# Feed-forward pieces of a fused attention and FFN kernel placed behind the second scores of a key step, three key steps per hidden pair, and VectorE's eviction ahead of its last reading

## What was changed

All net pieces of a key step stand together behind its second scores (`late_pieces`), none in step 0 of an odd unit, and ahead of the values only one low piece in the second step of each hidden pair (`early_piece`). A hidden pair takes three steps (from steps 1, 4, 7, 12; in the first unit 3, 6, 9, 12): two full pieces and the second low one of phase 0; the other low one ahead of the values, two full ones of phase 1; its two low ones. The projection takes steps 10 and 11, the second layer steps 1 to 12 with two full or four low pieces each. TensorE waits for its own last piece only where the phase changes. On VectorE the eviction goes ahead of the reading of the last hidden pair, and the addition of the projection ahead of the tests of the sums.

```diff
@@ -71,8 +71,8 @@
 X_GROW, Y_GROW, W_GROW = 8.0, 4.0, 64.0
 WF1_LIMIT, BF_LIMIT, GAMMA_LIMIT, BETA_LIMIT = 0.2 * W_GROW, 5.0, 2.5, 1.5
 B1_LIMIT, W1_LIMIT, W2_LIMIT = 10.0, 0.45 * W_GROW, 900.0 * W_GROW
-HIDDEN_AT, FIRST_HIDDEN_AT, PROJECTION_AT, BEFORE_PROJECTION = [0, 7, 14, 26], [5, 12, 19, 26], 21, 6
-OUT_AT, OUT_PIECES = 1, 3 * HB // 2
+HIDDEN_KTS, FIRST_HIDDEN_KTS, PROJECTION_KT, BEFORE_PROJECTION = [1, 4, 7, 12], [3, 6, 9, 12], 10, 6
+OUT_KT, OUT_KTS = 1, 3 * HB // 4
 RING, AHEAD = 6, 3
 NORM_UNITS, Y_UNITS = [3, 5, 7, 9], {11: 0, 13: 1, 15: 2}
 SUM_ROW, FIRST_COLUMN = [DK, DK - 1], [0, -DK]
@@ -1183,7 +1183,7 @@
                         if n > 0:
                             evict(b, n - 1)
                         if n % 2:
-                            hidden_split(b, i, HB // 2 - 1)
+                            hidden_pair(b, i, HB // 2 - 1)
                         if n % 2 == 0:
                             if n > 0:
                                 second_sums()
@@ -1196,9 +1196,8 @@
                                 attended(b, n - 1)
                             hidden_pair(b, i, 2)
                             if n > 0:
+                                add_projection(b, n - 1)
                                 check_sums(b, n - 1)
-                                add_projection(b, n - 1)
-                            hidden_read(b, i, HB // 2 - 1)
                         else:
                             first_sums()
                             if next_norm and n in NORM_UNITS:
@@ -1314,7 +1313,7 @@
                     a, g, c_ = PAIRED_UNITS[n]
                     if t == 0 and phase == 0:
                         projection_free(b, n)
-                    else:
+                    elif t == 0:
                         turns.taken()
                     for r in range(2):
                         z = r ^ phase
@@ -1344,7 +1343,7 @@
                     tok = slice(HALF_TOK * i, HALF_TOK * (i + 1))
                     if phase == 0 and pieces[0] == (0, 0):
                         hidden_free(b, i, d)
-                    else:
+                    elif phase == 1 and pieces[0] == (0, 0):
                         turns.taken()
                     for low, f in pieces:
                         for r in range(2):
@@ -1579,25 +1578,33 @@
                                                start=(kt == 0), stop=(kt == TILES - 1), skip_group_check=True)
                         mm.then_inc(pv_done, 1)
 
-                    def side_piece(unit, half):
+                    def early_piece(unit, kt):
+
+                        if unit % 2 == 0:
+                            for d, at in enumerate(HIDDEN_KTS if unit else FIRST_HIDDEN_KTS):
+                                if kt == at + 1:
+                                    hidden_part(b, unit // 2, d, 0, [(1, 0)], False)
+
+                    def late_pieces(unit, kt):
 
                         i = unit // 2
                         if unit % 2:
-                            phase, k = divmod(half - OUT_AT, OUT_PIECES)
+                            phase, k = divmod(kt - OUT_KT, OUT_KTS)
                             if phase in (0, 1):
-                                pieces = [(0, k)] if k < HB else [(1, 2 * (k - HB)), (1, 2 * (k - HB) + 1)]
-                                second_out_part(b, i, phase, pieces, k == OUT_PIECES - 1)
+                                full = HB // 2
+                                pieces = [(0, 2 * k), (0, 2 * k + 1)] if k < full else [(1, 4 * (k - full) + m) for m in range(4)]
+                                second_out_part(b, i, phase, pieces, k == OUT_KTS - 1)
                             return
-                        for d, at in enumerate(HIDDEN_AT if unit else FIRST_HIDDEN_AT):
-                            if d < HB // 2 - 1 and at <= half < at + 6:
-                                phase, k = divmod(half - at, 3)
-                                hidden_part(b, i, d, phase, ([(0, 0)], [(0, 1)], [(1, 0), (1, 1)])[k], k == 2)
-                            if d == HB // 2 - 1 and at <= half < at + 4:
-                                phase, k = divmod(half - at, 2)
-                                hidden_part(b, i, d, phase, [(0, k), (1, k)], k == 1)
-                        if unit > 0 and PROJECTION_AT <= half < PROJECTION_AT + 4:
-                            phase, t = divmod(half - PROJECTION_AT, 2)
-                            projection_part(b, unit - 1, t, phase)
+                        for d, at in enumerate(HIDDEN_KTS if unit else FIRST_HIDDEN_KTS):
+                            if kt == at:
+                                hidden_part(b, i, d, 0, [(0, 0), (0, 1), (1, 1)], False)
+                            elif kt == at + 1:
+                                hidden_part(b, i, d, 1, [(0, 0), (0, 1)], False)
+                            elif kt == at + 2:
+                                hidden_part(b, i, d, 1, [(1, 0), (1, 1)], True)
+                        if unit > 0 and PROJECTION_KT <= kt < PROJECTION_KT + 2:
+                            for t in range(2):
+                                projection_part(b, unit - 1, t, kt - PROJECTION_KT)
 
                     for n in range(AHEAD):
                         scores(n)
@@ -1606,14 +1613,14 @@
                             n = STEPS * unit + 2 * kt
                             if n + AHEAD < UNITS2 * STEPS:
                                 scores(n + AHEAD)
-                            side_piece(unit, 2 * kt)
                             if kt > 0:
+                                early_piece(unit, kt)
                                 values(unit, kt)
                             if n + AHEAD + 1 < UNITS2 * STEPS:
                                 scores(n + AHEAD + 1)
                             if kt == 0:
                                 values(unit, kt)
-                            side_piece(unit, 2 * kt + 1)
+                            late_pieces(unit, kt)
 
                 def transpose_y(b, cc, bank):
                     n = CHUNKS * b + cc
```

## What the kernel has to compute

```python
def attn(x):
    xh = x[:, :, :128]
    x1 = layernorm(xh + mha(xh, wq1, ...), g1, be1)
    xs = holt(x, 0.1, 0.1)
    x2 = layernorm(xs[:, :, :128] + mha(xs[:, :, :128], wq2, ...), g2, be2)
    y = concatenate([x1, x2], -1)
    return layernorm(y + relu(y @ w_ff1.T + b_ff1) @ w_ff2.T + b_ff2, g_ff, be_ff)
def ffn(x):
    return relu(x @ W1 + b1) @ W2 + b2
out = x + attn(xn) + ffn(xn)
```

## Baseline

| | |
|---|---|
| median of 3 runs | 2572.09 us |
| profiled execution | 2583.91 us, span 2582.3 us, granted clock 0.987 |
| TensorE busy | 2408.9 us, 93% of the span |
| ScalarE busy | 2210.1 us, 86% |
| VectorE busy | 1502.8 us, 58% |
| line 765 (exponentials) | 2048 of 1030 ns, 1313.0 + 664.4 us busy |
| line 1560 (scores), line 1577 (values) | 838.5 us; 720.7 + 357.2 us |
| lines 1359, 1385 (full pieces), 1356 (hidden, low) | 207.6, 207.6, 115.3 us |

### Its profile

The page is one execution under the profiler, slowest core; times in us unless marked ns, Lnnn a source line. Parts: engine busy times, 40 slices in busy tenths (PEclk is TensorE's granted clock), DMA queues, the critical chain, the costliest instruction groups (busy, mean ns, idle before and its releaser), DMA issues.

```text
span 2582.3 us, 118010 instructions
## 1 busy us (share of the span) xinstructions
PE 2408.9 (93%) x54529; PEld 1077.3 (42%) x54529; DVE 1502.8 (58%) x3315; ACT 2210.1 (86%) x2419; POOL 381.8 (15%) x375
## 2 busy tenths in 40 slices
PE   6899999999999999999999999999999999999995
PEld 4333333346633333334653333333565333333354
DVE  5355555567745555554774555555676555555576
ACT  5899999976499999996569999999657999999952
POOL 1100110003410020000440002000063001100043
PEclk9899999999999999998999999999999999999998
DMA  8100210006110030000620003000151001100001
GB/s 221 51 20 24 47 38 12 8 7 126 50 44 20 20 61 12 12 8 6 136 65 20 20 20 61 12 12 8 42 107 51 12 12 34 39 12 12 7 30 43
DMA packets 49878, 99.25 MB, mean 38 GB/s; under 512 B 7888, under 2 KB 32464, under 8 KB 48992
## 3 DMA queue, kind: packets, MB, share of 16 engines
q1 hardware_dynamic: 42880, 76.92, 10.9%
q0 software_dynamic: 6496, 14.69, 3.3%
HBM read 57.45 MB, written 34.08 MB: 35 GB/s over the span
## 4 chain that ended last, share of the span: by engine, by line
ACT 43%; PE 37%; issue 9%; DVE 9%; POOL 1%; DMA 1%; SPq 0%; DVEq 0%; ACTq 0%; POOLq 0%
ACT p_sb L765 28%; ACT area L765 13%; PE slot L1577 11%; PE slot L1560 6%; PE slot L1646 6%; PE slot L1662 5%; PE slot L1359 2%; PE slot L1462 2%; DVE hid_one L934 1%; PE slot L1356 1%; POOL p_sb L639 1%; PE slot L1385 1%; PE slot L1471 1%; DVE hid_parts L946 1%; DVE den L914 1%
## 5 line engine op out<-in xcount | busy, mean ns | idle before, releaser
L765 ACT ACTIVATE p_sb<-slot 128x1024 f32<-128x1024 f32 x1368 | 1313.0, 1030 | 69.0 <-PE slot L1560 59.0
L1560 PE MATMUL slot<-q_st,k_st 50*32 50x512 f16 x16384 | 838.5, 383 | 103.8 <-ACT p_sb L765 62.6
L1577 PE MATMUL slot<-p_sb,v_sb 64*32 64x512 f32 x10944 | 720.7, 592 | 2.4 <-ACT p_sb L765 2.2
L765 ACT ACTIVATE area<-slot 128x1024 f32<-128x1024 f32 x680 | 664.4, 1030 | 15.9 <-PE slot L1560 14.9
L1560 PEld LDWEIGHTS slot<-q_st,k_st 50*32 50x32 f16 x16384 | 232.9, 89 | 879.1 <-ACT p_sb L765 558.5
L1577 PE MATMUL slot<-area,v_sb 64*32 64x512 f32 x5440 | 357.2, 588 | 0.1
L934 DVE TENSOR_REDUCE hid_one<-slot 128x256 f32<-128x512 f32 x256 | 164.8, 686 | 280.2 <-PE slot L1356 280.2
L958 DVE SCALAR_TENSOR_TENSOR second<-slot,second 128x256 f32<-128x256 f32 x64 | 26.9, 421 | 441.0 <-PE slot L1382 441.0
L1359 PE MATMUL slot<-xt_parts,w_parts 64*32 64x512 f16 x4096 | 207.6, 380 | 2.5
L1385 PE MATMUL slot<-w_parts,hid_parts 64*32 64x512 f16 x4096 | 207.6, 378 | 1.8 <-issue 1.8
L1577 PEld LDWEIGHTS slot<-p_sb,v_sb 64*32 64x32 f32 x10944 | 182.6, 106 | 42.1 <-ACT p_sb L765 5.9
(11 more groups left out here) (127 smaller groups left out, 2359.3 us busy)
## 6 DMA issues: line engine op xcount, KB each, us to landing
part_dram<-p_sb SPq DMA_DIRECT2D x16, 1024.0 KB, 4.2
xn<-x SPq DMA_DIRECT2D x16, 512.0 KB, 4.4
second<-x SPq DMA_DIRECT2D x32, 256.0 KB, 3.0
ffn_dram<-second SPq DMA_DIRECT2D x32, 256.0 KB, 2.0
area<-ffn_dram SPq DMA_DIRECT2D x16, 512.0 KB, 5.1
out<-area SPq DMA_DIRECT2D x15, 512.0 KB, 3.4
k_st<-part_dram SPq DMA_DIRECT2D x24, 256.0 KB, 11.9
k_st<-part_dram POOLq DMA_DIRECT2D x48, 128.0 KB, 3.5
```

The lines of the kernel that those rows point to most:

```text
L765: act.activation(ring[n % RING], slot[n % 2][:, :], ACT.Exp, scale=0.25 / GROW ** 2).then_inc(exp_done, 1)
L1560: mm = pe.matmul(slot[n % 2][ROW * j:ROW * (j + 1), r * CHUNK:(r + 1) * CHUNK], k_st[rows_, pair, at:at + ROW], q_st[rows_, pair, c_ * CHU ...
L1577: mm = pe.matmul(o_banks[ROW * j:ROW * (j + 1), r * CHUNK:(r + 1) * CHUNK], v_flat[rows_of(r), a, kt, at:at + ROW], ring[n % RING][rows_of ...
```

## A guess before measuring

ScalarE's exponentials were taken to bound attention, floor 29.18 us a unit. Odd units gain 1.10 us 32 times, even 1.36 us 28 times, first units 2.7 us: 76 us off 2572.09 gives 2496 us, range 2478 to 2522.

## Timing with the edit

Run time went down by 2.9%.

The changed kernel takes 2499.25 us (median of 4 runs, 2495.88 to 2500.59) against 2572.93 us (4 runs, 2571.61 to 2576.33) for the kernel before: ratio 0.971, 95% interval 0.9693 to 0.9727. That is 73.7 us faster; 76 us and 2496 us were forecast.

A forecast was written before the change was run, and what follows sets the result against it.

The forecast's parts named there:

- The gap: TensorE idle 0.52 us behind second scores; two full or four low pieces fit in 0.44, saving odd steps 0.60 us.
- Start of a unit: No piece in step 0: stall of 0.57 us (odd) or 0.62 (even) falls to 0.07, gaining 0.50 or 0.55.
- Even units: Hidden pairs over three steps: the steps gain 0.81 us, with the start's 0.55 making 1.36 a unit.
- The 0.12 us a pair: Loss left per hidden pair in even units from the overfull step and hand-over, middle of 0.03 to 0.22 us.
- the hand-over: VectorE reads a hidden pair for 1.29 us before the next pair's piece, which starts 0.08 us late.
- The eviction: VectorE evicts ahead of the last pair's reading in odd units: counted as zero, 0.05 us at best.
- The cover named for it: Odd unit: the reading ends about 1 us before the first output piece, in step 1, needs the bank.
- The order of tests and addition: VectorE's tests of the sums behind the projection's addition free the bank three instructions earlier; counted as nothing.
- The waits: TensorE's waits between pieces of one phase go; no separate term in the sum.
- the third case: Rival: back-to-back full pieces wait for each other's sums, 0.23 us more each, 2580 us; chance 0.03.
- The second case: Rival: VectorE's hand-over is late for each pair, even units gain only their start, 2521 us; chance 0.12.
- the fourth: Rival: a lower granted clock in the steps without pieces; chance 0.02.

The follow-up runs named there:

- the run with odd units alone: Changed kernel with the pieces of even units back in their old places, odd units and VectorE's order as changed: 2527.0 us, ratio 0.9822.
- the run with the waits: Changed kernel with a wait for the piece before ahead of every piece, two low ones still counting as one: 2700.6 us, ratio 1.0482.

## Review

### Why the prediction held

**The gap.** The 0.52 us behind the second scores took two full pieces of 0.43 us together; odd units gained 30.35 − 29.29 = 1.06 us, forecast 1.10. Of these 0.47 are the start's and 0.59 the steps', forecast 0.50 and 0.60. The run with odd units alone shows it by itself.

**Start of a unit.** Forecast were 0.07 us left of 0.57 and 0.62. Odd units kept 0.10, even ones 0.19. This term was too large for even units, by some 0.12 us each: it took the exponential that the second scores of step 0 wait for at its length in the kernel before, and that one is longer now (below, under what was not expected).

**Even units.** The gain was 31.09 − 29.78 = 1.31 us, forecast 1.36. The 0.12 us a pair came out as 0.12 in the pair shown, and for the reasons named. TensorE in order of time, the second scores around the first step of a first pair, then a second pair's first piece behind its second scores:

```profile
255.30 0.41 PE L1559 MATMUL slot<-q_st,k_st 50*32 50x512 f16 x8
...
257.25 0.41 PE L1559 MATMUL slot<-q_st,k_st 50*32 50x512 f16 x8
...
260.80 0.40 PE L1559 MATMUL slot<-q_st,k_st 50*32 50x512 f16 x8
261.09 0.62 PE L1358 MATMUL slot<-xt_parts,w_parts 64*32 64x512 f16 x16
```

The overfull step puts 1.95 us between second scores where two exponentials take 1.82, and the hand-over (VectorE reads the first pair from 259.74 for 1.29 us) makes the second pair's piece start 0.29 us behind its scores and not 0.22: 0.07 late, forecast 0.08.

The sum, 32 × 1.06 + 28 × 1.31, is 70.6 us. A batch's first unit went from 30.23 to 29.50 us where no other stall held it, four times 0.73: 2.9 us, forecast 2.7. That makes 73.5 of the 73.7 measured.

**The eviction.** Counted at nothing, and nothing it is in the changed kernel. The cover named for it is real: VectorE's reading starts at 223.86 and takes 1.29 us, and the first piece starts at 226.13, 0.98 us after its end, forecast about 1. With the first piece in step 0 the reading costs 0.32 us a unit.

**The order of tests and addition** is the step of the forecast that failed. It was counted at nothing, because the next pair is due a step after the projection. Undone it costs 30 us, and alone on the kernel before it brings 8. The waits of the kernel before had shown it: TensorE's weight loads for the fourth pair waited 28 times for the addition, 10.8 us in all.

```profile
PEld slot L1359 <- DVE resid L927: 10.8, 28, 0.4
```

It belonged among the terms: some 8 of the 38 us given to the even units are its own. Of the 1.31 us that an even unit gained, 0.43 are the start's and 0.88 the rest's; 0.28 of these are the order's, so some 0.60 are left for the pieces, forecast 0.81. That the sum still came out is luck in this part: the forecast took this wait for a cost of the pieces' place, and the change, which holds both parts, removed both.

**The waits** got no price in the forecast. Alone they are worth 4 us by the units and 10 by the time. Their real part is the third case: it did not come about for pieces without waits, which do follow in 0.22 us. What a wait would do was priced too low, at 0.23 us a piece and 2580 us in all; the run with the waits has 0.29 us and 2700.6, since low pieces wait as well: there four of them keep TensorE 0.73 us, from 2372.28 to the next scores at 2373.01.

**The second case** did not come about: a pair starts 0.07 us late, not more. Nor did the fourth, a lower granted clock in the steps without pieces. The 0.02 given to it was the author's estimate; no run shows such a fall. The granted clock was 1.00 in these steps, from 252.70 to 258.00 in the kernel before and from 247.80 to 254.00 in the changed kernel, where TensorE waits 0.34 and 0.51 us at a time (ahead of the scores at 252.21 and 253.13). Over the whole profiled execution its mean was 0.991, against the 0.987 in the table of the kernel before.

### What to carry to other kernels

Where two engines alternate through two buffers, find the place in the loop at which the second engine has nothing it is waited for, measure that gap between starts (0.52 us here), and put whole groups of side work there. What stood ahead of the waited-for work did cost: with it moved into the gap the steps of an odd unit took 0.59 us less, though TensorE had been idle later (before, 0.45 us from the piece at 234.68 to the next scores at 235.13, of which a piece needs 0.22). Count what lies between two successive waited-for instructions, on either side of anything else: a low piece on either side of the first scores gave 29.78 us. And see that the members of a group follow each other without waits of their own (two full pieces took 0.43 us so, 0.72 with a wait), and that the engine that hands the buffer over does so first and its own tests later (the other order cost 1.08 us a unit).

### Not expected of the hardware

The exponentials of line 765 read 1030 ns on average before and 1078 ns after in the larger group, though they start hardly further apart: four from 250.11 to 253.77 take 3.66 us, 0.915 each, against 0.912 before. In the changed kernel they grew longer behind a stall, and overlapped more: 1.02 us for the one at 226.38, where the stall ends, 1.10 for the one at 233.64, eight exponentials later, and 1.14 at the start of the even unit below; why stays open. Scores wait for an exponential's end, so this takes from the room of the scores. It is what makes the rest at the start of even units larger than in odd ones. The exponential that the second scores of step 0 wait for, and those scores, in the odd unit and then in the even one:

```profile
222.63 1.06 ACT L765 ACTIVATE p_sb<-slot 128x1024 f32<-128x1024 f32 x1
223.74 0.41 PE L1559 MATMUL slot<-q_st,k_st 50*32 50x512 f16 x8 [0.51 <-ACT p_sb L765]
...
192.88 1.14 ACT L765 ACTIVATE area<-slot 128x1024 f32<-128x1024 f32 x1
194.07 0.41 PE L1559 MATMUL slot<-q_st,k_st 50*32 50x512 f16 x8 [0.51 <-ACT area L765]
```

The exponential that ends the stall starts at 226.38 and at 196.71, 2.64 us behind these scores in both units. What differs is the exponential ahead of them, 1.06 us in the odd unit and 1.14 in the even one, and so the four from it to the end of the stall take 3.75 and 3.83 us. Before, in the odd unit of the earlier trace rows, it was 1.03 us, the length that the forecast built in.

A full piece that waits for the full piece before started 0.49 us after that one's start with scores between them in the rows below, and 0.50 us with nothing between them in the run with all waits. TensorE in order of time, in the kernel before:

```profile
231.09 0.40 PE L1385 MATMUL slot<-w_parts,hid_parts 64*32 64x512 f16 x8
231.31 0.40 PE L1560 MATMUL slot<-q_st,k_st 50*32 50x512 f16 x8
231.58 0.41 PE L1385 MATMUL slot<-w_parts,hid_parts 64*32 64x512 f16 x8
...
232.67 0.40 PE L1560 MATMUL slot<-q_st,k_st 50*32 50x512 f16 x8
232.89 0.40 PE L1385 MATMUL slot<-w_parts,hid_parts 64*32 64x512 f16 x8
```

The piece at 231.58 starts 0.49 us after the one at 231.09 and 0.27 behind the scores between them. The piece at 232.89, whose predecessor started 1.31 us earlier, stands 0.22 behind its scores, as the values of the earlier trace rows stand 0.23 behind theirs: no cost of this wait shows. In the run with all waits two pieces back to back take 0.72 us, which is 0.50 and the 0.22 of the second. The modelled end of a full piece lies 0.40 us behind its start, so a waiting piece starts some 0.1 us after it; the third case had reckoned with 0.05, which is the step from VectorE's end to a piece.
